# A fourth looked-up tile per chunk in the first layer, with the folded rows in a PSUM bank of their own

## The diff under test

The first layer looks up four tiles of a chunk and gathers 12. The four looked-up tiles fill the bank `p_pick` (4 x 128 columns), so the folded rows go to `p_e`, and the four hidden sums alternate between `p_a` and `p_b`. The third hidden sum now waits for two reads by ScalarE. The tile `part_b`, whose space also holds the masked rows, grows by one part.

```diff
-PT = {0: 3, 1: 6, 2: 12, 3: 4}
+PT = {0: 4, 1: 6, 2: 12, 3: 4}
...
-        part_b = sb("part_b", [EP, 3, C, CT], BF16)
+        part_b = sb("part_b", [EP, 4, C, CT], BF16)
...
-        p_hid0 = [p_a, p_b, p_e, p_a]
+        p_hid0 = [p_a, p_b, p_a, p_b]
...
-        p_folded0 = p_pick[0:EP, PT[0] * EP:PT[0] * (EP + CR)]
+        p_folded0 = p_e[0:EP, 0:PT[0] * CR]
...
                 for j in range(4):
                     if j == 2:
 
-                        pe.wait_ge(s_hs[0], i2 * 4 + 1)
+                        pe.wait_ge(s_hs[0], i2 * 4 + 2)
```

## What the kernel has to compute

```python
h = maximum(layernorm(x), 0)
xs, xd = h[src], h[dst]                           # one row of 16 channels for each edge end
def reflection(a, b):
    return relu(concatenate([a, b], 1) @ W1.T + b1) @ W2.T + b2
F_s, F_d = householder(reflection(xs, xd)), householder(reflection(xd, xs))
L_sd = -einsum('eki,ekj->eij', F_s, F_d)
coef = deg_inv_sqrt[src] * deg_inv_sqrt[dst]
msg_s = coef * einsum('eij,ej->ei', L_sd, xd)     # added at src
msg_d = coef * einsum('eji,ej->ei', L_sd, xs)     # added at dst
x = x + relu(h - scatter_add(src, msg_s) - scatter_add(dst, msg_d))
```

## Where the time went without the edit

| what | before |
|---|---|
| median of the runs | 3346.55 us |
| the profiled execution: time, span | 3368.11 us, 3366.1 us |
| granted TensorE clock, mean of the span | 0.882 |
| busy: PE, DVE, POOL, ACT | 81%, 80%, 66%, 40% |
| chain that ended last: PE, DVE, POOL, issue | 32%, 22%, 17%, 17% |
| ten chunks of layer one, 657 to 845 us: PE, DVE, ACT, POOL busy | 176.48, 160.20, 101.87, 137.74 us |
| the same stretch: granted clock | 0.91 |

### One profiled run, no edit

How to read it: one execution, slowest core, us unless ns; L and a number is a source line. 1 busy time by engine, 2 the same in 40 slices (tenths; PEclk the granted TensorE clock), 3 DMA queues, 4 the chain that set the end, 5 groups by cost and what they waited for, 6 DMA issues and landing times.

```text
span 3366.1 us, 55513 instructions
## 1 busy us (share of the span) xinstructions
PE 2714.0 (81%) x16042; PEld 2155.4 (64%) x16042; DVE 2681.0 (80%) x5664; ACT 1334.2 (40%) x2368; POOL 2224.7 (66%) x2308
## 2 busy tenths in 40 slices
PE   5619989899898823999999997888648988889882
PEld 5507878788787713998898895555426665656561
DVE  8856988979898918999998896888725888888883
ACT  0004645556465502666666664545301212212120
POOL 0267767767777266887887873555426777777774
PEclk8657989989899956999999998999858999999996
DMA  3031111111111013211111112334302121221211
GB/s 118 9 110 19 19 31 18 32 17 18 31 19 32 21 16 115 30 30 30 27 29 30 30 22 67 119 111 118 96 3 42 37 53 31 56 53 39 51 33 25
DMA packets 152614, 150.21 MB, mean 45 GB/s; under 512 B 61663, under 2 KB 134597, under 8 KB 149372
## 3 DMA queue, kind: packets, MB, share of 16 engines
q1 hardware_dynamic: 85628, 126.25, 12.6%
q0 software_dynamic: 66944, 23.48, 7.0%
HBM read 119.56 MB, written 30.02 MB: 44 GB/s over the span
## 4 chain that ended last, share of the span: by engine, by line
PE 32%; DVE 22%; POOL 17%; issue 17%; DMA 6%; ACT 3%; DVEq 1%; POOLq 0%; ACTq 0%; SPq 0%
POOL gat L667 13%; PE p_ends L1956 12%; PE p_pair L2036 6%; DMA gat<-table,istage 4%; PE p_pair L2158 3%; DVE prod L1521 3%; PE p_ends L2049 2%; DVE wide L1591 2%; POOL last_rows L726 2%; DVE wide L1580 2%; DVE stat_m L1171 2%; DVE stat_m L1507 2%; PE p_pair L2024 2%; POOL starts L716 2%; PE p_e L2024 2%
## 5 line engine op out<-in xcount | busy, mean ns | idle before, releaser
L667 POOL DMA_INDIRECT gat<-table,istage x1750 | 1831.4, 1046 | 584.6 <-issue 465.5
L1956 PE MATMUL p_ends<-onehot,stat_m 128*112 128x448 bf16 x4000 | 952.1, 391 | 19.3 <-DVE onehot L1153 9.1
L1956 PEld LDWEIGHTS p_ends<-onehot,stat_m 128*112 128x112 bf16 (+1 forms) x4000 | 875.4, 305 | 73.5 <-issue 56.7
L1153 DVE TENSOR_SCALAR onehot<-iota_lo,lstage 128x448 bf16<-128x448 f16 x1000 | 338.5, 351 | 94.8 <-PE p_ends L1956 94.8
L862 ACT ACTIVATE hid<-p_pair,b1c 128x512 f32<-128x512 f32 x200 | 126.5, 684 | 503.0 <-PE p_pair L2296 503.0
L667 POOL DMA_INDIRECT gat<-table2f,istage x200 | 199.3, 996 | 151.1 <-ACT wide L985 98.0
L2036 PEld LDWEIGHTS p_pair<-w,hid 128*128 128x128 f32 x1600 | 211.4, 206 | 51.0 <-issue 49.2
L797 ACT ACTIVATE ea<-iota_lo,lstage 128x448 f16<-128x448 f16 x200 | 122.1, 658 | 294.3 <-PE p_ends L1956 229.8
L2158 PE MATMUL p_pair<-stat_m,tabs 112*112 112x512 f16 x800 | 194.8, 387 | 36.4 <-ACT stat_m L979 21.5
L2036 PE MATMUL p_pair<-w,hid 128*128 128x32 f32 x1600 | 217.7, 288 | 0.0
L2318 PE MATMUL p_pair<-w2t,hid 128*128 128x256 f32 x800 | 206.2, 403 | 10.3 <-DVEq L1853 10.1
(11 more groups left out here) (336 smaller groups left out, 5432.6 us busy)
## 6 DMA issues: line engine op xcount, KB each, us to landing
onehot<-digits_t SPq DMA_DIRECT2D x100, 336.0 KB, 3.8
gat<-table,istage POOLq DMA_INDIRECT x1750, 2.4
running<-wide SPq DMA_DIRECT2D x15, 1280.0 KB
stat_m<-starts SPq DMA_DIRECT2D x10, 1600.0 KB, 6.4
onehot<-digits_t SPq DMA_DIRECT2D x50, 224.0 KB
stat_m<-digits_t SPq DMA_DIRECT2D x50, 178.5 KB
packed<-digits_t SPq DMA_DIRECT2D x25, 336.0 KB
stat_m<-digits_t SPq DMA_DIRECT2D x25, 336.0 KB, 4.3
```

The source lines that it names most:

```text
L667: pool.indirect_dma_start(row(s, t, d), None, table, bass.IndirectOffsetOnAxis(istage[:, s, d, t:t + 1], 0)).then_inc(landed[s], 16)
L1153: row = v.tensor_scalar(onehot_row(4, g, 0, k), iota_lo[0:EP, :], lstage[:, s, 0, t:t + 1], None, ALU.is_equal)
L1956: last = te.matmul(acc, masks[:, s, q, :, g * og + k], onehot_row(ring, g, d, k), start=False, stop=False, skip_group_check=True)
```

## A guess before measuring

The prediction took TensorE to pace the first layer: +0.43 us lookup and +0.22 us fold make +0.65 us a chunk, over 50 chunks 32.5 us, with small clock, scan and gather terms about cancelling. It gave 3379 us, range 3364 to 3391.

## Measured

Slower: a run takes 0.87% more time than it did.

The kernel is slower: 3381.69 us median after the change (3377.74 to 3393.51, 11 executions) against 3348.13 us before (3343.46 to 3374.09, 11 executions taken beside them), a ratio of 1.0087 with a 95% interval of 1.0067 to 1.0108. The medians lie 33.6 us apart (1.00%), the means 30.5 us (0.91%), as two of the eleven executions of before took 3370.1 and 3374.09 us.

A forecast was written before the change was run, and what follows sets the result against it.

The forecast's parts named there:

- The lookup: First layer, TensorE: the eight lookup matmuls grow from 384 to 512 columns, 1.30 to 1.73 us, +0.43 us a chunk.
- the fold: First layer, TensorE: the fold goes from six passes in 0.66 us to eight, +0.22 us a chunk.
- The terms that were to cancel: First layer: the 0.91 clock adds a little; VectorE-led block scans and one gather fewer before the first chunk offset it.
- Does the lookup or the fold hide?: First layer: neither hides; the lookup already outlasts the ScalarE copy it covers, the fold stands directly in the chain.
- The banks: Hidden sums: no cost seen; ScalarE has read the second bank by 715.05 us, TensorE reaches the third sum at 715.65.
- VectorE: First layer: masking, 0.61 us for 384 columns, grows about 0.2 us, column masks about as much; off the chain.
- the way to the other side: Rival, first layer: GpSimd sets the pace; a gather fewer saves 1.35 us a chunk, 67 us; faster by over 0.3%: 0.06.

## Afterwards

### Why the prediction was right

The forecast was 3379 us, between 3364 and 3391, slower with a chance of 0.86; measured were 3381.69 us and +33.6 us between the medians, a ratio of 1.0087 (1.0067 to 1.0108). Some times below are compared "at equal clock", because executions of one kernel differ with the granted clock that they draw: a straight line of time against mean granted clock, with one slope for all kernels, was fitted to 103 executions, and the level of before is taken from that of a kernel. For the change this gives +33.9 us (3.2 either way).

**The main cause.** TensorE sets the pace of the first layer, and the change makes its part of every chunk 0.65 us longer: eight lookup matmuls of 512 columns in place of 384, and a fold of eight passes in place of six. A chunk went from 16.72 to 17.37 us. With only this part of the change made, three tiles looked up and 13 gathered as before, the kernel took 3384.08 us, ratio 1.0104 (1.0077 to 1.0131). With this part alone taken out of the changed kernel, the period fell back to 16.73 us, and at equal clock 28.6 of the 33.9 us were gone.

**The sum.** The lookup was forecast at 1.73 us and took 1.73; the fold at 0.88 and took 0.88. The Trainium skill, page "TensorE: Matmul & The Clock Gate", section "Wait — 56ns, not 53.3ns?", gives 215.7 ns from start to start of 512-column matmuls back to back at 2.4 GHz; the trace agrees, 1.73 us / 8 = 216 ns. Over the layer, 50 x 0.65 = 32.5 us was forecast. Against the kernel with only its banks changed, the time up to the first block scan grew by 12.8 us (474.81 to 487.60), a block of ten chunks by 5.5 us (177.8 to 183.3, both with a short half-clock stretch behind the scan), and the last part by 3.4 us (139.3 to 142.7): 12.8 + 3 x 5.5 + 3.4 = 32.7 us. That sum goes by chosen blocks. As traced, one block of the kernel with the banks changed took 183.68 us, with a longer half-clock stretch, and one of the changed kernel 185.2, and the layer as a whole ended 28.7 us later (1153.41 to 1182.10). That the sum of the chosen blocks comes so near to 32.5 is in part luck.

**The terms that were to cancel.** The forecast let the slow clock add a little, and the scans and one gather fewer ahead of the first chunk take as much back, without working out either. Two of the three show. At half clock the same lookup rose from 2.56 to 3.41 us, 0.85 instead of 0.43, and five of the nine slowed lookups of the changed kernel lie ahead of the first scan. A block of ten chunks rose by 5.5 and not 6.5 us; around each scan the chain runs through VectorE for some 12 us, which would explain it, as a longer TensorE costs nothing there. The gather fewer does not show: with one gather a chunk left out of the kernel before, the first scan began at 471.21 us, in the profiled execution of before at 469.88. That the terms cancelled so closely is luck, as no size had been given to them.

**Does the lookup or the fold hide?** The forecast said that neither does. With the lookup as narrow as before and the fold of four tiles kept, the period was 16.95 us, 0.23 above before: the fold comes through in full. The wider lookup is the other 0.42 us of it.

**The banks.** The forecast saw no cost, with ScalarE 0.6 us ahead of the third hidden sum. With the banks alone changed the ratio was 1.0002 (0.9981 to 1.0023), and in the changed kernel ScalarE is still 0.61 us ahead.

**VectorE.** It was forecast to grow by about 0.2 us a chunk in the masking and as much in the column masks, off the chain. The masking grew by 0.13 us (0.61 to 0.74), each of the four column masks by 0.03 us (345 to 372 ns), 0.11 us in all. Both were sized too large. In the steady chunks the chain passes neither, as forecast. Once a block it does pass the column masks: behind each scan TensorE's first lookup waits for them. With TensorE's part taken out of the changed kernel, so that its masks were wide and its lookup narrow, that lookup started 7.92 us behind the start of the last eleven scans of a block, against 7.70 with only the banks changed. Over the four blocks' scans this is about 0.8 us, a cost that the forecast put at nothing.

**GpSimd, the way to the other side.** The forecast gave 3279 us if its 17.5 us of work a chunk set the pace. It does not: with one gather a chunk left out of the kernel before and nothing put in its place, the ratio was 0.9991 (0.9961 to 1.0021) and the period unchanged at 16.72 us. The margin is thin, though. With 13 gathers and only the banks changed, GpSimd waited for a buffer only 3.1 us in a block of 177.85 us, and the two waits of 12.6 us read in the profile of before came in a block that was 9.5 us longer because the clock stayed at half behind its scan. In the changed kernel that wait is 21.2 us in ten chunks: the gather's time, and the longer chunks, turned into idle time of an engine that isn't the limit.

**What stays open.** Without TensorE's part the changed kernel is still 5.3 us (3.3 either way) above before at equal clock, of which the column masks explain about 0.8, and TensorE's part alone costs 36.0 us, slightly more than the whole change. The two ends miss each other by 7 us, near the edge of what these runs resolve, and the steady chunks show nothing of it. The comparison at equal clock also takes the clock as drawn independently of the kernel, and that is not shown.

### What to carry to other kernels

In this kernel, moving work from GpSimd to TensorE could only have paid if GpSimd had set the pace. Look for the giver's wait in the chain of the stage, not at its busy share, nor at how close its own work comes to the period (17.5 of 17.8 us here, and a gather less was worth nothing measurable). Price the receiver by the operation's own duration, times the number of periods, when its piece stands in the chain. Where one execution's time hangs on the granted clock, compare stretches at the same clock or fit the clock out; two single profiles can be off by more than half of the effect, as here (+12.5 us for +33.6). And when parts are added up from chosen stretches, put the total as traced beside them (32.7 and 28.7 us here).

### What the runs showed of the hardware

- The granted clock explains most of the scatter between executions of the kernel before: 43 of them lie between 3341.84 and 3379.1 us at mean clocks from 0.890 down to 0.878 (correlation -0.91), and the fit over all kernels gives 2.5 us for each 0.001.
- Behind idle times of TensorE of the same length, the clock stayed at half for a short or a long time. In one execution of one kernel (the changed one without TensorE's part for the fourth tile), idle times of 7.44, 7.44 and 7.43 us during three scans came with mean clocks of 0.70, 0.87 and 0.57 over the 40 us from each scan on, with TensorE busy 32 to 33 us each time, and with blocks of 184.0, 178.06 and 187.78 us. So a long one costs nearly 10 us per block here.
- A VectorE compare of f16 against a scalar took 345 ns for 112 x 384 elements and 372 ns for 112 x 512 (means; the medians are 311 and 344), a third more elements for 8 to 11% more time, or 0.26 ns for each further element of a partition by the medians. The masking, with an operand in PSUM, went from 603 to 737 ns for the same step, 22% more, or 1.05 ns for each.
